# The normalising step of the layer norms between the layers: from VectorE to ScalarE, with the whole order of work planned anew

## Chip, cores and metric

One Trainium2 chip, 8 cores. Every core runs the same program on its own share of the data; the metric is the device time in microseconds of the slowest core, the median of several runs.

## What is computed

The input is 4 sequences of 1024 tokens of 128 features. Each pair of cores works on one sequence; both compute the first two stages in full, and each finishes half of the tokens. Cut to what matters here:

```python
# L0_attn: four pre-norm layers, causal attention with ALiBi, 16 heads of 8
for i in range(4):
    xn = layer_norm(x, ln1_w[i], ln1_b[i])
    x = x + mha(xn, mask, in_proj_w[i], in_proj_b[i], out_proj_w[i], out_proj_b[i])
    xn = layer_norm(x, ln2_w[i], ln2_b[i])
    h = jax.nn.gelu(xn @ ffn1_w[i].T + ffn1_b[i], approximate=False)
    x = x + (h @ ffn2_w[i].T + ffn2_b[i])
return layer_norm(x, final_w, final_b)
# around it, each stage with a residual and a plain norm
x = _layernorm(x + _L0_attn_ref(x, ...))
x = _layernorm(x + _L0_ffn_ref(x, ...))     # ternary gated FFN, 128 -> 512 -> 512 -> 512 -> 128
x = _layernorm(x + _L1_attn_ref(x, ...))    # differential attention
x = _layernorm(x + _L1_ffn_ref(x, ...))     # 8 experts, top 1
```

The step in question is (x - mean) * rstd, for each token, in the norms of the four layers, in the first norm of all, and in the final norm and the plain one behind the layers.

## The kernel before

**Tiles.** A token tile is 128 tokens (partitions) by 128 features. The 8 tiles of a sequence form three blocks of 4, 2 and 2 tiles. A "unit" is one block, one layer and one team of 4 heads; there are 48 causal units (four layers x three blocks x four teams, numbered 0 to 47) and 8 of the differential attention. For each unit TensorE computes the scores twice: with queries on partitions ("score", line 1173), of which VectorE takes the maximum (`maxima`, lines 1602 and 1608), and turned, with keys on partitions ("turned", line 1186), which ScalarE exponentiates (`exp`, line 1511); the probabilities then meet the values (`values`, line 1231). The maxima of a unit must reach the query buffer ahead of its turned scores: POOL splits them into two bf16 parts, TensorE turns them (line 1242), VectorE copies them out (`max_out`, line 1626, tile `maxT`), and a DMA on SP's queue writes them into the query rows (`max_rows`, line 981).

**Sides.** A "side" is what a block does between the attention of one layer and that of the next: turn the attention output, project, add the residual, norm "first", FFN (hidden, gelu, ffn2), add, norm "second", project q, k and v, split q and k into three bf16 parts, and load them by DMA into the attention's buffers (`load`, line 855, twelve issues, and one more for the position rows from the second layer on). Sides 0 to 2 are the first norm and projection; sides 3 to 14 are the three blocks of four layers. The last three also scale, add the residual and apply norm "third". A norm is a chain over two engines:

```python
stats   (DVE, one for each tile)  bn_stats
moments (DVE)                     bn_aggr for each tile, then var_eps = var + EPS
root    (POOL, line 1100)         rstd = var_eps ** -0.5
norm    (DVE, line 1683)          (x - mean) * rstd, one for each tile, for a "third" in place
```

There are 30 such chains and 80 tiles: 8 in the first norm, 64 in the layers, 8 in norm "third". The norms of the ternary stage and behind it (`t_norm`, `own_norm`) are other code.

**What sets the order.** `make_plan` lists every task with an engine, a cost, what it comes after, a rank and the semaphores that it signals; `Plan.run` places the tasks greedily by those costs and writes out an order for each engine, which the engines' blocks then follow, each in order. Seven PSUM banks are shared by scores and by the items of the sides. On TensorE scores are issued in fills of one or two, a pair on the two halves of the rows: two scores, two turned, or one of each. A task's cost or engine thus shifts the order on all five queues. Exp and gelu belong to different tables of ScalarE; a change is a table load.

**Behind the layers** comes the ternary stage, in two halves h of the tokens (lines 1341, 1351, 1362): gate and up, two 512 x 512 layers with gelu, w3, and a norm. The gates of h = 1 need `t_turn` (line 1255 with `x`), the turned output of norm "third" of sides 13 and 14, and ScalarE's copy of it (line 1523).

Of the kernel before, what the change touches and what calls it, by code (L numbers as in the profile page):

```python
# [7 lines left out]
ALU = mybir.AluOpType  # L8
ACT = mybir.ActivationFunctionType
# [3 lines left out]
P = 128  # L13
# [400 lines left out]
def make_plan(units, sides):  # L414
# [12 lines left out]
    def norm(who, which, nt, after, rank=1, spread=True):  # L427

        for t in range(nt):
            add("DVE", ("stats", who, which, t), 0.28, after, rank, signals=(f"stats{chain_of(who)}",))  # L430
        add("DVE", ("moments", who, which), 0.16 * nt + 0.25, [("stats", who, which, t) for t in range(nt)], rank,
            signals=(f"moments{chain_of(who)}",) * nt + (f"var{chain_of(who)}",))
        add("POOL", ("root", who, which), 0.4 + 0.15 * nt, [("moments", who, which)], 0, signals=(f"rstd{chain_of(who)}",))
        for t in range(nt):
            add("DVE", ("norm", who, which, t), 0.34, [("root", who, which)], rank, signals=(f"xhat{chain_of(who)}",))
        return [("norm", who, which, t) for t in range(nt)]
# [258 lines left out]
def build(nc, x_in, own_in, layer_wi, layer_wo, layer_f1, layer_f2, layer_cols, layer_rows,  # L695
# [4 lines left out]
    with ctx:  # L700
# [47 lines left out]
        var_eps = sb("var_eps", [P, QT])  # L748
        rstd = sb("rstd", [P, QT])
        v_augs = [sb(f"v_aug{i}", [P, QT, HEADS, HD + 1]) for i in range(2)]  # L750

# [200 lines left out]
        with nc.Block() as block:  # L952
# [85 lines left out]
            def _(g):  # L1038
# [58 lines left out]
                def root(k, which):  # L1097
                    a = sides[k]
                    g.wait_ge(C[f"var{a.chain}"], value(f"var{a.chain}", ("moments", k, which)))
                    nc.gpsimd.tensor_tensor(rstd[:, a.own], var_eps[:, a.own], neg_half[:, 0:a.nt], ALU.pow)\  # L1100
                        .then_inc(C[f"rstd{a.chain}"], 1)

                def rest(k, x_):
# [340 lines left out]
            def _(e):  # L1444

                def copy(k, name):
# [15 lines left out]
                    nc.scalar.activation(dst, src, ACT.Identity, bias=bias_, scale=scale_).then_inc(C["emptied"], 1)  # L1462

                def gelu(k):
                    a = sides[k]
# [107 lines left out]
                def expert_gelu(b, n, f):  # L1573
                    if n >= 2:
# [6 lines left out]
                group_of = [u.pv0 + i for u in units for i in u.last_group]  # L1581
                does = {"copy": copy, "gelu": gelu, "k_out": k_out, "part1": part1, "part2": part2, "exp": exp, "evac": evac,
                        "t_copy": tern_copy, "silu": silu, "g1": tern_gelu("h1", hidA, S_H1, N["g1"]),
# [9 lines left out]
            def _(v):  # L1593
# [75 lines left out]
                def moments(k, which):  # L1669
# [6 lines left out]
                    nc.vector.tensor_scalar(var_eps[:, a.own], mv[:, a.own, 1], EPS, None, ALU.add).then_inc(C[f"var{c}"], 1)  # L1676

                def norm(k, which, t):
                    a = sides[k]
                    c, at = a.chain, a.base + t  # L1680
                    dst = x[:, a.tile0 + t, :] if which == "third" else xhat[:, at, :]
                    v.wait_ge(C[f"rstd{c}"], value(f"rstd{c}", ("root", k, which)))
                    nc.vector.tensor_scalar(dst, x[:, a.tile0 + t, :], mv[:, at, 0:1], rstd[:, at:at + 1],
                                            ALU.subtract, ALU.mult).then_inc(C[f"xhat{c}"], 1)

# [211 lines left out]
                def expert_add(b, e):  # L1897
                    v.wait_ge(M["gate"], value("gate", ("e_gate", b)))
                    v.wait_ge(M["e_tmp"], value("e_tmp", ("e_tmp", b, e)))
                    for t in range(OWN * b, OWN * (b + 1)):  # L1900
# [3 lines left out]
                does = {"maxima": maxima, "found": found, "max_out": max_out, "copy_out": copy_out, "recip": recip, "add": add,  # L1904
                        "stats": stats_, "moments": moments, "norm": norm, "scale": scale, "scale2": scale2, "q_out": q_out,
                        "v_out": v_out, "rest": rest, "part3": part3, "mul": mul, "t_scale": tern_scale, "t_add": tern_add,
# [109 lines left out]
```

## Time and profile before

| | |
|---|---|
| median of 3 runs | 844.57 us (842.85 to 845.23) |
| profiled execution | 843.58 us |
| span of its slowest core (core 2) | 841.1 us; the eight cores 832.3 to 841.1 us |
| mean granted TensorE clock | 0.958 to 0.963 of full speed |
| attention stage of the four layers | about 45 to 566 us of the span |
| ternary stage | about 566 to 691 us |
| differential attention, experts | about 691 to 841 us |

Times in the rows below are microseconds from the span's start on core 2. PE is TensorE, PEld its weight loads (they overlap PE), DVE VectorE, ACT ScalarE, POOL GpSimd, SPq the queue of SyncE that issues the DMAs. "Busy" of PE is not PE at its peak, since matmuls are pipelined. The profiled execution took 843.58 us, 2.5 more than the span of its slowest core and 1.0 less than the median.

### The profile page before, as it was taken

The page shows a single profiled execution, that of the slowest core. Times are in us where ns is not written, and L with a number is a line of the kernel's source. Part 1 is how long each engine was busy: PE and PEld are TensorE (multiplying, and loading weights), DVE is VectorE, ACT ScalarE, POOL GpSimd, SP SyncE. Part 2 cuts the span into 40 slices and gives each one's busy share as a digit, 9 for nine tenths or more (in the row PEclk, how much of TensorE's full clock was granted, in tenths as well). Part 3 has the DMA queues.
Part 4 walks back from the last instruction along what each step waited for, and adds up shares of the span by engine and source line. Part 5 has one row for each costly group of instructions (what it writes and reads, how often), then busy time and mean ns, then how long its engine had stood idle before and what let it go on. Part 6 is the DMA issues. An engine that isn't in the chain of part 4 may idle for free.

```text
span 841.1 us, 22638 instructions; the slowest of 8 cores (832.3 to 841.1 us)
## 1 busy us (share of the span) xinstructions
PE 758.2 (90%) x7904; PEld 428.7 (51%) x7904; DVE 597.6 (71%) x1479; ACT 562.2 (67%) x1085; POOL 214.2 (25%) x336
## 2 busy tenths in 40 slices
PE   4579999999899999999899999988999479998996
PEld 3345555555455555545565555544553314343996
DVE  3679888998678886988787877932240489992443
ACT  2258778878898789788587988783331117879552
POOL 1224234314523334431523442230100101212000
PEclk9679999999999999999899999999999759999999
DMA  5445303100100210100201010020011310000000
GB/s 113 121 129 172 97 2 84 27 20 6 39 3 22 64 26 20 44 2 9 77 10 37 18 52 2 9 102 7 26 38 50 100 26 3 2 3 1 2 7 7
DMA packets 38488, 33.17 MB, mean 39 GB/s; under 512 B 6896, under 2 KB 33520, under 8 KB 38128
## 3 DMA queue, kind: packets, MB, share of 16 engines
q1 hardware_dynamic: 38384, 31.74, 13.7%
q8 instruction: 70, 1.15, 0.6%
q14 instruction: 34, 0.28, 0.1%
HBM read 16.23 MB, written 0.26 MB: 20 GB/s over the span
## 4 chain that ended last, share of the span: by engine, by line
PE 64%; DVE 9%; issue 9%; ACT 8%; SPq 6%; DMA 3%; POOL 1%; POOLq 0%; ACTq 0%; DVEq 0%
PE psum L1231 15%; PE psum L1173 10%; PE psum L1186 8%; DVE parts L1608 7%; PE psum L1351 7%; SPq L855 5%; ACT probs L1511 5%; PE psum L1284 4%; PE psum L1292 3%; PE psum L1202 3%; PE psum L1314 2%; PE psum L1418 2%; PE psum L1427 2%; DMA k_buf<-k_part 2%; PE psum L1341 2%
## 5 line engine op out<-in xcount | busy, mean ns | idle before, releaser
L1511 ACT ACTIVATE probs<-psum 128x512 f32<-128x512 f32 (+1 forms) x736 | 378.9, 587 | 91.2 <-PE psum L1186 44.0
L1608 DVE TENSOR_REDUCE parts<-psum 128x4 f32<-128x512 f32 (+1 forms) x704 | 400.6, 618 | 46.4 <-PE psum L1202 22.6
L1173 PE MATMUL psum<-k_buf,q_buf 64*128 64x512 bf16 (+3 forms) x896 | 212.3, 352 | 25.0 <-DMA q_buf<-q_part 7.5
L1186 PE MATMUL psum<-q_buf,k_buf 64*128 64x256 bf16 (+3 forms) x1408 | 201.2, 276 | 8.1 <-DMA q_buf<-maxT 4.5
L1231 PE MATMUL psum<-probs,v_aug 128*9 128x256 f32 (+3 forms) x2816 | 189.9, 383 | 5.4 <-ACT probs L1511 5.0
L1173 PEld LDWEIGHTS psum<-k_buf,q_buf 64*128 64x128 bf16 x896 | 66.1, 95 | 133.2 <-issue 42.7
L1202 PE MATMUL psum<-eye,later 64*128 64x128 bf16 (+1 forms) x1280 | 118.5, 210 | 0.0
L1058 POOL TENSOR_TENSOR o_rec<-o_sum,minus_one 128x8 f32<-128x8 f32 (+1 forms) x42 | 84.0, 2000 | 102.7 <-DVE o_sum L1635 102.5
L1202 PEld LDWEIGHTS psum<-eye,later 64*128 64x128 bf16 x1280 | 88.7, 97 | 21.2 <-issue 3.5
L1186 PEld LDWEIGHTS psum<-q_buf,k_buf 64*128 64x128 bf16 x1408 | 75.7, 95 | 45.7 <-ACT probs L1511 14.4
L1231 PEld LDWEIGHTS psum<-probs,v_aug 128*9 128x9 f32 x2816 | 59.7, 90 | 71.3 <-issue 17.6
L1602 DVE TENSOR_REDUCE parts<-psum 128x4 f32<-128x512 f32 (+1 forms) x96 | 53.7, 591 | 12.7 <-PE psum L1202 12.1
L1047 POOL CAST max_bf<-neg_max 128x8 bf16<-128x8 f32 (+1 forms) x56 | 11.0, 196 | 179.7 <-DVE neg_max L1618 179.7
L1578 ACT ACTIVATE k_buf<-psum,eb 128x256 f32<-128x256 f32 x64 | 26.6, 471 | 23.9 <-PE psum L1418 22.3
L1292 PE MATMUL psum<-f,hid 128*128 128x128 f32 x256 | 36.5, 286 | 2.5 <-ACT hid L1468 1.4
L1284 PE MATMUL psum<-xnT,f 128*128 128x256 f32 (+1 forms) x96 | 38.1, 504 | 0.0
L1648 DVE TENSOR_TENSOR x<-xb,psum 128x256 f32<-128x256 f32 (+1 forms) x24 | 12.1, 505 | 33.0 <-PE psum L1292 22.6
L1292 PEld LDWEIGHTS psum<-f,hid 128*128 128x128 f32 x256 | 31.1, 191 | 7.4 <-DVE parts L1608 2.9
L1100 POOL TENSOR_TENSOR rstd<-var_eps,neg_half 128x2 f32<-128x2 f32 (+1 forms) x30 | 24.2, 806 | 32.8 <-DVE var_eps L1676 31.3
L1518 ACT ACTIVATE o_sb<-psum 128x256 f32<-128x256 f32 (+1 forms) x56 | 25.3, 452 | 10.5 <-PE psum L1231 10.2
L1061 POOL TENSOR_TENSOR attn<-o_sum,o_rec 128x64 f32<-128x64 f32 (+1 forms) x56 | 18.7, 334 | 50.0 <-DVE o_rec L1640 46.7
L1511 ACT ACT_TABLE_LOAD x12 | 15.4, 1283 | 23.1 <-PE psum L1186 22.9
(153 smaller groups left out, 821.6 us busy)
## 6 DMA issues: line engine op xcount, KB each, us to landing
k_buf<-k_part SPq DMA_DIRECT2D x36, 128.0 KB, 2.4
q_buf<-q_part SPq DMA_DIRECT2D x60, 64.0 KB, 2.0
q_buf<-q_part SPq DMA_DIRECT2D x24, 128.0 KB, 2.5
k_buf<-k_part SPq DMA_DIRECT2D x48, 64.0 KB, 2.0
f<-in_layer_f SPq DMA_DIRECT2D x8, 256.0 KB, 3.3
th<-in_tern_h SPq DMA_DIRECT2D x2, 1024.0 KB, 6.6
f<-in_moe_w SPq DMA_DIRECT2D x8, 256.0 KB, 4.8
th<-in_moe_w SPq DMA_DIRECT2D x8, 256.0 KB, 3.2
```

The lines of the kernel that those rows point to most:

```text
L855: e.dma_start(buf[block::ROW_BLOCKS], src).then_inc(signal, 16)
L1058: nc.gpsimd.tensor_tensor(o_rec[:, p, 0:nt], o_sum[:, p, 0:nt, :, HD], minus_one[:, 0:nt, :], ALU.pow).then_inc(A["o_step"], 1)
L1173: mm = nc.tensor.matmul(b[:, col:col + m], queries_of(u)[rows, pair, r * P:(r + 1) * P], k_buf[rows, u.layer % 2, pair, kb * HALF:kb * HAL ...
L1186: mm = nc.tensor.matmul(b[:, col:col + w], k_buf[rows, u.layer % 2, pair, j * P:(j + 1) * P], queries_of(u)[rows, pair, c0:u.W], start=beg ...
L1202: return nc.tensor.matmul(dst, later[rows, turned, part, :], ones, start=False, stop=ends)
L1231: mm = nc.tensor.matmul(bank(PV_BANK)[32 * h:32 * h + HD + 1, c0:u.W], v_augs[u.layer % 2][:, j, TEAM * u.team + h, :], probs[:, (u.st0 + ...
L1284: nc.tensor.matmul(dst[:, 0:a.W], f1[:, a.ffn, f * P:(f + 1) * P], turned_of(a), start=True, stop=True)\
L1292: mm = nc.tensor.matmul(dst[:, token_cols(t)], hids[a.chain][:, f, token_cols(t)], f2[:, a.ffn, f, :], start=f == 0, stop=f == FT - 1)
L1351: mm = nc.tensor.matmul(dst, w[:, i, f * P:(f + 1) * P], src[:, i, tern_cols(h)], start=i == 0, stop=i == FT - 1)
L1511: nc.scalar.activation(probs[:, at % PROBS, 0:u.seen(i)], b, ACT.Exp).then_inc(A["exp_done"], 1)
L1602: taken = nc.vector.tensor_reduce(parts[:, r, h:h + 3:2, c:c + m // P], b[:, 0:2 * m].rearrange("p (h c k) -> p h c k", h=2, k=P), op=ALU. ...
L1608: taken = nc.vector.tensor_reduce(parts[:, r, h, c:c + m // P], b[:, col:col + m].rearrange("p (c k) -> p c k", k=P), op=ALU.max, axis=AX.X)
```

## The change

The step (x - mean) * rstd becomes x * rstd + shift with shift = -mean * rstd, computed by ScalarE as an Identity activation with a scale and a bias for each token. VectorE writes -mean behind var_eps (one small instruction for each chain, 30 in all), POOL multiplies it by rstd behind the root (30), and the 80 norm instructions go from DVE's queue to ACT's, at rank 0, which places them ahead of exps that are ready. The plan is run again with these costs.

```diff
-        add("DVE", ("moments", who, which), 0.16 * nt + 0.25, [("stats", who, which, t) for t in range(nt)], rank,
-            signals=(f"moments{chain_of(who)}",) * nt + (f"var{chain_of(who)}",))
-        add("POOL", ("root", who, which), 0.4 + 0.15 * nt, [("moments", who, which)], 0, signals=(f"rstd{chain_of(who)}",))
+        add("DVE", ("moments", who, which), 0.16 * nt + 0.36, [("stats", who, which, t) for t in range(nt)], rank,
+            signals=(f"moments{chain_of(who)}",) * nt + (f"var{chain_of(who)}",) * 2)
+        add("POOL", ("root", who, which), 0.6 + 0.15 * nt, [("moments", who, which)], 0, signals=(f"rstd{chain_of(who)}",) * 2)
         for t in range(nt):
-            add("DVE", ("norm", who, which, t), 0.34, [("root", who, which)], rank, signals=(f"xhat{chain_of(who)}",))
+            add("ACT", ("norm", who, which, t), 0.34, [("root", who, which)], 0, signals=(f"xhat{chain_of(who)}",))
...
+                    g.wait_ge(C[f"rstd{a.chain}"], value(f"rstd{a.chain}", ("root", k, which)) - 1)
+                    nc.gpsimd.tensor_tensor(shift[:, a.own], shift[:, a.own], rstd[:, a.own], ALU.mult).then_inc(C[f"rstd{a.chain}"], 1)
...
+                def norm(k, which, t):
+                    a = sides[k]
+                    c, at = a.chain, a.base + t
+                    dst = x[:, a.tile0 + t, :] if which == "third" else xhat[:, at, :]
+                    e.wait_ge(C[f"rstd{c}"], value(f"rstd{c}", ("root", k, which)))
+                    nc.scalar.activation(dst, x[:, a.tile0 + t, :], ACT.Identity, bias=shift[:, at:at + 1], scale=rstd[:, at:at + 1])\
+                        .then_inc(C[f"xhat{c}"], 1)
...
-                    nc.vector.tensor_scalar(dst, x[:, a.tile0 + t, :], mv[:, at, 0:1], rstd[:, at:at + 1],
-                                            ALU.subtract, ALU.mult).then_inc(C[f"xhat{c}"], 1)
+                    nc.vector.tensor_scalar(shift[:, a.own], mv[:, a.own, 0], -1.0, None, ALU.mult).then_inc(C[f"var{c}"], 1)
```

The number of table loads stays at 31. The order of the five queues changes from the first side on; the part from the differential attention to the end is as before. Three places follow, first as it stood, then as it stands.

**SP's queue about the loads of side 9** (layer 2's block 0 for layer 3: `q_part` and `k_part`, 512 columns) and the maxima of unit 34 (`maxT` 4x4x128). Before:

```order
L967 DMA q_buf<-in_q_extra 16x8x512
L855 DMA q_buf<-q_part 16x8x512 x3
L855 DMA k_buf<-k_part 16x8x512 x3
L855 DMA q_buf<-q_part 16x8x512 x2
L855 DMA k_buf<-k_part 16x8x512 x2
L981 DMA q_buf<-maxT 4x4x128
L855 DMA q_buf<-q_part 16x8x512
L855 DMA k_buf<-k_part 16x8x512
```

With the change:

```order
L968 DMA q_buf<-in_q_extra 16x8x512
L856 DMA q_buf<-q_part 16x8x512 x3
L856 DMA k_buf<-k_part 16x8x512 x3
L982 DMA q_buf<-maxT 4x4x128
L856 DMA q_buf<-q_part 16x8x512 x2
L856 DMA k_buf<-k_part 16x8x512 x2
L856 DMA q_buf<-q_part 16x8x512
L856 DMA k_buf<-k_part 16x8x512
```

The `maxT` row, that of unit 34, moves from behind ten loads of side 9 to behind six.

**ACT's queue at the end of the attention stage**, from side 13's gelu (`hid`) on. Before:

```order
L1468 ACT_TABLE_LOAD
L1468 ACTIVATE hid<-hid 128x1024
L1518 ACTIVATE o_sb<-psum 128x256
L1511 ACT_TABLE_LOAD
L1511 ACTIVATE probs<-psum 128x512 x12
L1511 ACTIVATE probs<-psum 128x384 x4
```

The last two rows come once more behind another `o_sb`, and then the table load of the gates. With the change, from the load of the exp table on (what follows is an `o_sb`, 13 exps and the table load of the gates):

```order
L1522 ACT_TABLE_LOAD
L1522 ACTIVATE probs<-psum 128x384 x4
L1522 ACTIVATE probs<-psum 128x512 x2
L1529 ACTIVATE o_sb<-psum 128x256
L1522 ACTIVATE probs<-psum 128x512 x3
L1472 ACTIVATE xhat<-x,shift,rstd 128x128 x2
L1522 ACTIVATE probs<-psum 128x512 x7
L1472 ACTIVATE x<-x,shift,rstd 128x128 x2
L1522 ACTIVATE probs<-psum 128x384 x4
L1522 ACTIVATE probs<-psum 128x512 x3
```

Two pairs of norms of side 13 now stand among the last exps, of which 36 instead of 32 come behind the last load of the exp table.

**PE's queue in the ternary stage**, from the last layer-two tiles of h = 0 (`th`) to the first of h = 1; `ident,x` first is `t_turn` of h = 1, then `p_turn` of h = 0. Before:

```order
L1351 MATMUL psum<-k_buf,th 128x512 x8
L1255 MATMUL psum<-ident,x 128x128 x4
L1362 MATMUL psum<-tw,probs 128x128 x16
L1341 MATMUL psum<-xnT,tw 128x512 x7
L1255 MATMUL psum<-ident,x 128x128 x4
L1341 MATMUL psum<-xnT,tw 128x512
L1375 MATMUL psum<-xnT,dwi 128x512 x2
L1383 MATMUL psum<-dwi,xnT 128x128 x4
```

With the change:

```order
L1354 MATMUL psum<-k_buf,th 128x512 x8
L1365 MATMUL psum<-tw,probs 128x128 x16
L1258 MATMUL psum<-ident,x 128x128 x4
L1344 MATMUL psum<-xnT,tw 128x512 x4
L1258 MATMUL psum<-ident,x 128x128 x4
L1344 MATMUL psum<-xnT,tw 128x512 x2
L1378 MATMUL psum<-xnT,dwi 128x512 x2
L1386 MATMUL psum<-dwi,xnT 128x128 x4
L1344 MATMUL psum<-xnT,tw 128x512 x2
L1354 MATMUL psum<-probs,th 128x512 x16
```

The turn of `ident,x` for h = 1 moves from ahead of w3 (`tw,probs`) to behind it, directly ahead of the gates that read it, and the last two up matmuls move from ahead of the differential projections (`dwi`) to the place directly ahead of h = 1's next layer.

## Rows read from the trace of the kernel before

**Rows 1.** Windows: stretch, length, busy us (instructions) by engine, granted clock, DMA share, GB/s.

```profile
45.00:566.00 521.00, 492.99 (x6139) 276.19 (x6138) 434.47 (x1069) 418.54 (x810) 179.88 (x262) 0.99 0.15 43
```

**Rows 2.** Waits, 45 to 566 us: us in total, times, longest.

```profile
PEld psum L1173 <- ACT probs L1511: 29.5, 62, 1.8
PEld psum L1173 <- DVE parts L1608: 21.1, 46, 0.9
```

**Rows 3.** Windows: block 2 of layer 1 (units 20-23), of layer 2 (units 32-35).

```profile
250.80:305.20 54.40, 51.89 (x684) 30.62 (x682) 47.20 (x121) 42.89 (x85) 17.57 (x27) 1.00 0.13 35
381.40:442.30 60.90, 56.95 (x697) 34.20 (x697) 50.83 (x129) 45.19 (x90) 20.39 (x31) 0.94 0.13 34
```

**Rows 4.** Timeline of SP's queue, 402 to 411 us: start, us, line, tiles, count.

```profile
402.46 1.88 SPq L855 DMA_DIRECT2D q_buf<-q_part  x3
...
407.62 1.25 SPq L855 DMA_DIRECT2D k_buf<-k_part  x2
408.92 0.56 SPq L981 DMA_DIRECT2D q_buf<-maxT  x1
```

**Rows 5.** Timelines of DVE and ACT, same stretch; brackets: idle before, releaser.

```profile
407.06 0.20 DVE L1626 COPY maxT<-psum 16x128 bf16<-16x128 bf16 x1
...
404.89 0.86 ACT L1511 ACTIVATE probs<-psum 128x384 f32<-128x384 f32 x2
...
411.70 0.60 ACT L1511 ACTIVATE probs<-psum 128x512 f32<-128x512 f32 x1 [3.19 <-PE psum L1186]
```

**Rows 6.** Windows: columns as in rows 1.

```profile
416.00:420.00 4.00, 4.00 (x27) 2.61 (x27) 2.34 (x6) 3.07 (x6) 0.07 (x1) 0.50 0.00 0
```

**Rows 7.** Groups by form: count, busy us, mean ns, idle before.

```profile
L1683 DVE TENSOR_SCALAR xhat<-x,mv,rstd 128x128 f32<-128x128 f32 x72 | 21.6, 348 | 3.8 <-POOL rstd L1100 3.7
...
L1676 DVE TENSOR_SCALAR var_eps<-mv 128x2 f32<-128x2 f32 x20 | 3.9, 194 | 0.7
...
L1739 DVE SCALAR_TENSOR_TENSOR probs<-psum,tcols,k_buf 128x512 f32<-128x512 f32 x8 | 5.9, 742 | 16.9 <-PE psum L1231 14.8 <-PE psum L1341 2.0
...
L1462 ACT ACTIVATE xnT<-psum,lcols 128x256 f32<-128x256 f32 x16 | 9.1, 571 | 6.4 <-PE psum L1255 6.4
L1500 ACT ACTIVATE k_part<-k 128x256 bf16<-128x256 f32 x8 | 3.3, 413 | 0.8 <-POOL k L1107 0.6
L1462 ACT ACTIVATE xnT<-psum 128x256 f32<-128x256 f32 x8 | 3.1, 390 | 3.3 <-PE psum L1255 3.3
L1500 ACT ACTIVATE k_part<-k 128x512 bf16<-128x512 f32 x4 | 2.5, 630 | 0.3 <-DVE k L1728 0.3
...
L1049 POOL TENSOR_TENSOR max_bf<-neg_max,max_bf 128x8 bf16<-128x8 f32 x40 | 8.2, 204 | 3.2
```

**Rows 8.** Timelines of DVE, POOL and ACT at the start.

```profile
10.37 1.10 DVE L1683 TENSOR_SCALAR xhat<-x,mv,rstd 128x128 f32<-128x128 f32 x4
...
12.23 0.70 POOL L1100 TENSOR_TENSOR rstd<-var_eps,neg_half 128x2 f32<-128x2 f32 x1 [5.54 <-DVE var_eps L1676]
...
12.80 0.78 ACT L1462 ACTIVATE xnT<-psum,lcols 128x512 f32<-128x512 f32 x1 [10.56 <-PE psum L1255]
```

**Rows 9.** Timeline of ACT: end of the attention stage; hidden copies of side 14.

```profile
546.88 1.28 ACT L1511 ACT_TABLE_LOAD   x1 [1.88 <-PE psum L1186]
...
557.70 7.45 ACT L1511 ACTIVATE probs<-psum 128x512 f32<-128x512 f32 x15
...
591.74 1.61 ACT L1462 ACTIVATE hid<-psum,lcols 128x256 f32<-128x256 f32 x4
```

**Rows 10.** Chain that ended last, 609 to 624 us: start, us, what.

```profile
609.09 0.14 issue
...
613.04 6.01 PE psum L1341 x14
619.05 0.44 PE psum L1255 x4
```

**Rows 11.** Timeline of ACT behind the last gelu of h = 0.

```profile
608.98 0.59 ACT L1523 ACTIVATE xnT<-psum 128x512 f32<-128x512 f32 x1
```

More of the change, by code:

```diff
@@ L749, in build @@
         rstd = sb("rstd", [P, QT])
+        shift = sb("shift", [P, QT])
         v_augs = [sb(f"v_aug{i}", [P, QT, HEADS, HD + 1]) for i in range(2)]
@@ L1581, in _ @@
                 group_of = [u.pv0 + i for u in units for i in u.last_group]
-                does = {"copy": copy, "gelu": gelu, "k_out": k_out, "part1": part1, "part2": part2, "exp": exp, "evac": evac,
+                does = {"copy": copy, "norm": norm, "gelu": gelu, "k_out": k_out, "part1": part1, "part2": part2, "exp": exp, "evac": evac,
                         "t_copy": tern_copy, "silu": silu, "g1": tern_gelu("h1", hidA, S_H1, N["g1"]),
@@ L1676, in moments @@
                     nc.vector.tensor_scalar(var_eps[:, a.own], mv[:, a.own, 1], EPS, None, ALU.add).then_inc(C[f"var{c}"], 1)
[L1678 to L1682, printed above, removed]
-                    nc.vector.tensor_scalar(dst, x[:, a.tile0 + t, :], mv[:, at, 0:1], rstd[:, at:at + 1],
-                                            ALU.subtract, ALU.mult).then_inc(C[f"xhat{c}"], 1)
+                    nc.vector.tensor_scalar(shift[:, a.own], mv[:, a.own, 0], -1.0, None, ALU.mult).then_inc(C[f"var{c}"], 1)
                 def scale(k):
@@ L1904, in _ @@
                 does = {"maxima": maxima, "found": found, "max_out": max_out, "copy_out": copy_out, "recip": recip, "add": add,
-                        "stats": stats_, "moments": moments, "norm": norm, "scale": scale, "scale2": scale2, "q_out": q_out,
+                        "stats": stats_, "moments": moments, "scale": scale, "scale2": scale2, "q_out": q_out,
                         "v_out": v_out, "rest": rest, "part3": part3, "mul": mul, "t_scale": tern_scale, "t_add": tern_add,
```

## The prediction

> **What bounds the kernel now.** I read the windows by stage first. In the attention stage of the four layers, 521 of the span's 841.1 us, PE is busy for 493.0 us, DVE for 434.5 (83%) and ACT for 418.5 (80%) [rows 1]. So PE sets the pace, and DVE and ACT, which free its banks, come close behind it and close to each other. The waits say the same: PE's weight loads for scores waited 29.5 us for ACT's exps and 21.1 us for DVE's maxima in this stage, never more than 1.8 us at a time [rows 2]. A step that goes from DVE to ACT thus goes from one engine that is not the bound to another that is not, and its direct worth is small. What can be large is the order, which is planned anew; so I looked next for places where the old order loses time, and then for places where the new one does.
>
> One such place stands out. Block 2 of layer 2 and block 2 of layer 1 do the same work, but the first takes 60.9 us and the second 54.4 [rows 3]. The timelines show why: SP issues ten loads of side 9 from 402.46 to 408.87 us (four rows, of which the first and the last stand here), and the DMA that brings unit 34's maxima comes behind them at 408.92 [rows 4], although DVE had written these maxima at 407.26 [rows 5]. No turned tile of unit 34 can start without them; ACT's exps stop at 405.75 and go on at 411.70 [rows 5]. Right behind this stall the granted clock of PE is 0.50 for a while, its lower level of 1.2 GHz, with PE busy all the time [rows 6]: the stall is paid twice. I take the difference of the two blocks, 6.5 us, as the price of both.
>
> **The change, part by part.** All prices are of the profiled execution (843.58 us, 1.0 under the median).
>
> *The instruction itself.* On DVE a norm takes 348 ns alone [rows 7], and 1.10 us for four in a row [rows 8], so about 0.27 each. ACT shows no such form. From below it is bounded by a plain copy out of SBUF: 413 ns for 256 columns and 630 for 512 make 0.85 ns a column, so about 0.30 us for 128. From above comes the price of operands for each partition: the same copy out of PSUM takes 571 ns with a scale and a bias column and 390 without, 181 ns more [rows 7]; together 0.485 us. I take this upper value for one alone, since the new norm has both columns. In a row it is less: four copies of 256 columns with one such column took 1.61 us, 0.40 each [rows 9]; less 0.11 for 128 columns and 0.09 more for the second operand give 0.38. A pair thus takes about 0.87 us on ACT.
>
> *The chain* gets two links: DVE's negation (0.19 us, as var_eps of the same size) and POOL's product, 0.20 us by the nearest row [rows 7]. In the middle of the stage a side has tens of us until its block is needed again, so I cost them at nothing there; without that cover it would be 0.4 us for each of the 30 chains.
>
> *Start.* ACT's new order puts the four norms of side 0 and the two of side 1 ahead of the copy of side 0, which started at 12.80. Side 1's root started at 12.23; four norms no longer stand ahead of it on DVE (1.10 us) and a negation does: 12.23 - 1.10 + 0.19 = 11.32. Root 0.70, hand-over 0.14 [rows 10], product 0.20, two norms 0.87: 13.2 us, so the copy comes **0.4 us later** [rows 8]. Bounds: 0, if the loads of side 0 end later anyway, and 0.8, if the chain's hand-overs take double.
>
> *The stall at unit 34.* In the new order only seven DMAs of side 9, not eleven, stand ahead of unit 34's maxima on SP's queue. I take **-6.5 us** [rows 3], bounds -6.5 and 0. Late next is ACT: it has the exps that no longer wait, and the norms as well.
>
> *ACT in the rest of the stage.* 66 of the 80 norms lie in this stage (8 come ahead of it, 6 behind). Four of them are the next term; 62 x 0.38 = 23.6 us are new work on ACT, 5.6% of its 418.5. DVE loses 66 x 0.27 = 17.8 us and gets 24 negations of 0.19: 13.2 us less, 3.0% of its 434.5 [rows 1]. If PE's waits for each engine grow and shrink in that proportion, that is 29.5 x 0.056 = 1.7 more and 21.1 x 0.030 = 0.6 less [rows 2]: **+1.1 us**. The cover is ACT's idle time of 102 us; bounds 0 and, if a third of the 23.6 shows, 7.9.
>
> *End of the stage.* Behind the table load at 546.88 ACT runs exps almost without a gap, 15 of them in 7.45 us [rows 9], while DVE has nothing left to do; the gates wait for the last of them. The two pairs of norms of side 13 stand in that stretch now: 4 x 0.38 = **+1.5 us**. Below: 0, if they fill waits such as the 1.88 us ahead of that table load [rows 9]. Above: 3.5, if the four exps more that now come behind the last exp table cost 4 x 0.50 as well.
>
> *Ternary stage.* Here PE is the chain, one matmul after another [rows 10]. The turn of norm "third" for h = 1 ran in a gap ahead of w3 and ACT copied it under w3 [rows 11]. Now it comes behind w3: 0.44 us for the turn [rows 10], 0.59 for the copy, while PE waits [rows 11], and two hand-overs of 0.14 make 1.3. And the last up matmuls now stand directly ahead of the next layer, which needs VectorE's product of the last: 0.74 [rows 7] and two hand-overs, 1.0. Together **+2.3 us**; bounds 1.3 (the product hidden) and 3.6 (a table load of 1.28 us [rows 9], once hidden under w3, shows as well).
>
> From the differential attention on the order is the same: 0.
>
> **Sum:** 0.4 - 6.5 + 1.1 + 1.5 + 2.3 = -1.2 us, so 842.4 for the profiled execution, and 844.57 - 1.2 = **843.4 us** against the median. A measurement of this kernel can tell about 0.3% (2.5 us) from no change; -1.2 is inside.
>
> **Rivals.**
> - *ACT has room.* It idles for 102 us of the stage; the norms fit in, and both ACT terms (1.1 and 1.5) vanish: 0.4 - 6.5 + 2.3 = -3.8, **840.8 us**. For it speaks that the two engines' loads end nearly as far apart as before (421 and 444 us, after 434 and 418), with their places exchanged. Against it: at the end of the stage ACT has nearly no gap. If the new order also removes one more stall like that of unit 34, half as long (3.3 us), it is 837.5.
> - *ACT becomes the bound* (slower). Norms are put ahead of ready exps, in groups of two and four; each group keeps a bank from PE for 0.9 us (a pair) to 1.6 (four). If a third of the 23.6 us shows instead of 1.1: -1.2 - 1.1 + 7.9 = +5.6, **850.2 us**. It ends slower than before by more than 0.3% once about 4.8 us, a fifth, show. For it speaks that the dearer engine gets the work (0.38 against 0.27 us); against it, that ACT is idle a fifth of the time. The Trainium skill (ScalarE: Activation LUTs, section Rules for kernel authors) gives additions and multiplications to VectorE and not to ScalarE; by that rule it comes out this way. The rows agree with its order of the two engines for this step [rows 7 to 9], though not that the slower one is on the path.
> - *The stall stays or moves* (slower). Seven issues of about 0.63 us still stand ahead of unit 34's maxima, 4.4 us, and the clock may fall again. Then the 6.5 us are not won: -1.2 + 6.5 = +5.3, **849.9 us**.
>
> **How the numbers follow.** The forecast (842.4 on the profiled run, 843.4 on the median) has a chance of 0.40, with a range of its own from 840 to 848: faster 0.12, same 0.21, slower 0.07. ACT has room: 0.32 (faster 0.28, same 0.04). ACT the bound: 0.17 (slower 0.16). The stall stays: 0.11 (slower 0.10; the last two have 0.02 of same between them). Together faster 0.40, same 0.27, slower 0.33. The range goes from 836 (the first rival with the second stall removed, 837.5, and the ternary term 1.0 smaller, at its bound) to 853 (the second rival, 850.2, with the start 0.4 and the ternary term 1.3 larger, at their bounds, and another us of ACT).
>
> **What would show it.** Right: ACT's norm rows at 0.45 to 0.5 us; DVE's busy time in the stage down by about 13 us and ACT's up by 25; no exp idle of over 3 us between units 33 and 34 and no clock of 0.50 there; `t_turn` of h = 1 behind w3, with PE idle for about 0.8 us ahead of the gates, and h = 1's next layer some 2 us later after the gates' start than now. Wrong: the attention stage longer although that stall is gone, with PE's waits for exps far above 29.5 us (ACT the bound); a maxima DMA again behind loads, with exps idle for 3 us or more and the clock at its lower level behind it (the stall moved); the end of the stage not later although its norms stand there (ACT has room).

## The result, and the profile after

The changed kernel takes 856.8 us (median); against the kernel before, run beside it, the ratio is 1.0145, with a 95% interval from 1.0115 to 1.0175. I had forecast 843.4 us and a range from 836 to 853: the time is outside it, on the slower side. Some executions are slower, with a lower clock on one die; the ratios and intervals here leave those out, the medians do not. The profiled execution took 854.62 us. Its page says at the top:

```profile
span 852.8 us, 22749 instructions; the slowest of 8 cores (844.8 to 852.8 us)
...
PE 763.6 (90%) x7904; PEld 424.2 (50%) x7904; DVE 581.7 (68%) x1429; ACT 590.2 (69%) x1165; POOL 220.4 (26%) x366
```

The span grew by 11.7 us. To see where, I compared the ends of the last exps of single units in both traces, and in the ternary stage the starts of two PE tasks:

| stretch | before | after | difference |
|---|---|---|---|
| start to the end of unit 3 | 77.4 | 77.2 | -0.2 |
| unit 3 to unit 33 | 328.4 | 339.0 | +10.6 |
| units 34 and 35 | 36.5 | 30.2 | -6.3 |
| unit 35 to unit 45 | 99.3 | 109.0 | +9.7 |
| units 46 and 47 | 24.5 | 18.0 | -6.5 |
| gates of h = 0 to the next layer of h = 1 | 57.6 | 62.1 | +4.5 |

Behind that nothing differs by more than 0.2. Of the last row 1.7 us are not the change's (see the ternary stage below). Below, "the stage" is the time from the last exp of unit 3 to that of unit 47 in the profiled execution: 488.7 us before, 496.2 after. Two pairs of kernels below share all rows up to there and differ in it by 1.8 and 4.6 us, so 5 us of a stage tell little by themselves. Each trace holds all eight cores, though, and in the median of their stages these pairs differ by 0.9 and 1.3; the table of experiments has it too. It is 486.6 us before and 495.1 after.

The stage of both kernels, as windows (columns as in rows 1), before and after:

```profile
77.40:566.10 488.70, 464.28 (x5773) 260.62 (x5772) 407.64 (x1006) 395.87 (x767) 169.73 (x248) 0.99 0.12 34
```

```profile
77.20:573.40 496.20, 464.63 (x5773) 253.74 (x5772) 396.54 (x964) 418.63 (x832) 174.23 (x272) 1.00 0.12 34
```

PE is as busy as before. What grew is its idle time, from 24.4 to 31.6 us.

The windows of the whole attention stage, as in rows 1, and of units 34 and 35:

```profile
43.90:573.40 529.50, 495.50 (x6139) 270.19 (x6138) 423.33 (x1027) 441.45 (x876) 184.38 (x286) 0.99 0.15 42
416.20:446.40 30.20, 27.48 (x395) 16.42 (x386) 24.95 (x66) 24.82 (x51) 9.19 (x17) 1.00 0.13 33
```

DVE has 11 us less to do and ACT 23 more [rows 1], about as forecast (13 and 25), and yet the stage is longer. In the second row the clock is 1.00, where it had fallen to 0.50 [rows 6]; behind unit 33 it fell on all eight cores of before, and on one of the change's. The timeline of SP's queue shows why:

```profile
407.20 1.88 SPq L856 DMA_DIRECT2D q_buf<-q_part  x3
409.12 3.09 SPq L856 DMA_DIRECT2D k_buf<-k_part  x3
412.26 0.58 SPq L982 DMA_DIRECT2D q_buf<-maxT  x1
412.88 1.19 SPq L856 DMA_DIRECT2D q_buf<-q_part  x2
```

The maxima of unit 34 now leave behind six loads of side 9, not ten [rows 4]. The timeline of ACT there, and the groups by form of the new instructions:

```profile
410.35 2.06 ACT L1522 ACTIVATE probs<-psum 128x512 f32<-128x512 f32 x4
412.41 0.88 ACT L1472 ACTIVATE xhat<-x,shift,rstd 128x128 f32<-128x128 f32 x2
413.19 2.20 ACT L1522 ACTIVATE probs<-psum 128x512 f32<-128x512 f32 x5
```

```profile
L1472 ACT ACTIVATE xhat<-x,shift,rstd 128x128 f32<-128x128 f32 x72 | 30.8, 495 | 14.9 <-POOL shift L1104 14.9
...
L1688 DVE TENSOR_SCALAR shift<-mv 128x2 f32<-128x2 f32 x20 | 3.2, 162 | 0.0
```

The 3.19 us without exps [rows 5] are gone. A norm takes 495 ns on ACT (I had 485), a pair 0.88 (0.87), a negation 162 ns. A pair stands here between exps without a gap on either side, and that is the rule: of the 24 groups of norms in the stage (norms in a row on ACT, 28.2 us), 24 have an exp or an output copy behind them without a gap, and 20 have ACT busy right ahead of them. The times of the semaphores tell when the exp behind a group could have started: 20 groups have one, 15 of these had it ready before they began, and only 2.5 of the 20.4 us of these 20 fall into time in which ACT would have idled.

### The profile page after: what moved, and what is told of

The parts are those of the page before. It is cut to its first block, busy times and chain, and to the rows that moved or that the text cites. A ratio compares the mean times of both kernels' runs of the same rounds, so it can differ in the third digit from the quotient of the medians.

```text
span 852.8 us, 22749 instructions; the slowest of 8 cores (844.8 to 852.8 us)
## 1 busy us (share of the span) xinstructions
PE 763.6 (90%) x7904; PEld 424.2 (50%) x7904; DVE 581.7 (68%) x1429; ACT 590.2 (69%) x1165; POOL 220.4 (26%) x366
## 4 chain that ended last, share of the span: by engine, by line
PE 62%; ACT 9%; issue 9%; DVE 8%; SPq 7%; DMA 4%; POOL 1%; ACTq 0%; POOLq 0%; DVEq 0%
PE psum L1234 15%; PE psum L1176 10%; PE psum L1189 7%; PE psum L1354 7%; SPq L856 6%; DVE parts L1619 6%; ACT probs L1522 5%; PE psum L1287 4%; PE psum L1295 3%; PE psum L1205 3%; DMA k_buf<-k_part 2%; PE psum L1421 2%; PE psum L1430 2%; PE psum L1317 2%; PE psum L1344 2%
## 5 line engine op out<-in xcount | busy, mean ns | idle before, releaser
L1176 PE MATMUL psum<-k_buf,q_buf 64*128 64x512 bf16 (+3 forms) x896 | 195.3, 351 | 29.3 <-DMA k_buf<-k_part 7.1
L1189 PE MATMUL psum<-q_buf,k_buf 64*128 64x256 bf16 (+3 forms) x1408 | 184.3, 275 | 6.1 <-DMA q_buf<-maxT 3.4
L1176 PEld LDWEIGHTS psum<-k_buf,q_buf 64*128 64x128 bf16 x896 | 60.1, 95 | 131.4 <-issue 40.3
L1205 PE MATMUL psum<-eye,later 64*128 64x64 bf16 (+1 forms) x1280 | 113.5, 210 | 0.0
L1189 PEld LDWEIGHTS psum<-q_buf,k_buf 64*128 64x128 bf16 x1408 | 68.7, 95 | 56.9 <-ACT probs L1522 21.8
L1234 PEld LDWEIGHTS psum<-probs,v_aug 128*9 128x9 f32 x2816 | 59.8, 90 | 73.4 <-ACT probs L1522 19.6
L1205 PEld LDWEIGHTS psum<-eye,later 64*128 64x128 bf16 x1280 | 84.3, 97 | 21.6 <-issue 3.1
L1589 ACT ACTIVATE k_buf<-psum,eb 128x256 f32<-128x256 f32 x64 | 26.6, 473 | 23.8 <-PE psum L1421 22.3
L1472 ACT ACTIVATE xhat<-x,shift,rstd 128x128 f32<-128x128 f32 x72 | 30.8, 495 | 14.9 <-POOL shift L1104 14.9
L1646 DVE COPY o_sum<-psum 128x72 f32<-128x72 f32 (+1 forms) x56 | 13.7, 244 | 33.1 <-PE psum L1253 32.9
L1354 PE MATMUL psum<-probs,th 128*128 128x512 f32 x64 | 30.0, 624 | 1.5 <-DVE probs L1743 1.5
```

Of the source, the lines that this page charges most:

```text
L1176: mm = nc.tensor.matmul(b[:, col:col + m], queries_of(u)[rows, pair, r * P:(r + 1) * P], k_buf[rows, u.layer % 2, pair, kb * HALF:kb * HAL ...
L1189: mm = nc.tensor.matmul(b[:, col:col + w], k_buf[rows, u.layer % 2, pair, j * P:(j + 1) * P], queries_of(u)[rows, pair, c0:u.W], start=beg ...
L1205: return nc.tensor.matmul(dst, later[rows, turned, part, :], ones, start=False, stop=ends)
L1234: mm = nc.tensor.matmul(bank(PV_BANK)[32 * h:32 * h + HD + 1, c0:u.W], v_augs[u.layer % 2][:, j, TEAM * u.team + h, :], probs[:, (u.st0 + ...
L1354: mm = nc.tensor.matmul(dst, w[:, i, f * P:(f + 1) * P], src[:, i, tern_cols(h)], start=i == 0, stop=i == FT - 1)
```

## The experiments

Two theories stood at first. **ACT**: its time shows where it holds back ready exps, my second rival. **Order**: the order, planned anew, is what costs. I added others as these fell. All ratios are to the kernel before, measured beside; times and stages are in this table:

| kernel | order | norms on | stage | stage, median of 8 cores | median time | ratio (95%) |
|---|---|---|---|---|---|---|
| before | before's | DVE | 488.7 | 486.6 | 844.57 | |
| the change | the change's | ACT | 496.2 | 495.1 | 856.80 | 1.0145 (1.0115 to 1.0175) |
| oldorder_act | before's | ACT | 501.7 | 500.2 | 860.84 | 1.0166 (1.0131 to 1.0200) |
| neworder_dve | the change's | DVE | 511.3 | 505.5 | 868.31 | 1.0269 (1.0236 to 1.0302) |
| chain_only | before's | DVE | 489.2 | 489.0 | 845.53 | 1.0018 (1.0006 to 1.0030) |
| dve_twice | before's | DVE, twice | 497.9 | 495.2 | 851.82 | 1.0089 (1.0072 to 1.0107) |
| probe_busy | before's | DVE, 66 spares on ACT | 494.3 | 494.1 | 853.36 | 1.0084 (1.0057 to 1.0112) |
| probe_idle | before's | DVE, 66 spares on ACT | 489.5 | 486.5 | 845.94 | 0.9999 (0.9984 to 1.0015) |
| oldorder_pool | before's | POOL | 518.1 | 514.1 | 872.22 | 1.0323 (1.0298 to 1.0348) |
| act_twice | the change's | ACT, twice | 524.4 | 522.4 | 882.13 | 1.0445 (1.0417 to 1.0474) |
| probe_after | the change's | ACT, and 80 spares | 524.1 | 521.3 | 883.71 | 1.0462 (1.0435 to 1.0490) |
| one_act | the change's | ACT, one for a side | 498.2 | 494.0 | 854.24 | 1.0127 (1.0105 to 1.0149) |
| split_groups | the change's, ACT's row apart | ACT | 503.1 | 502.1 | 861.93 | 1.0215 (1.0197 to 1.0234) |
| turn_first | the change's, w3 apart | ACT | 498.0 | 496.0 | 854.02 | 1.0095 (1.0074 to 1.0116) |
| late_norms | new | ACT | 492.9 | 493.3 | 852.65 | 1.0102 (1.0081 to 1.0124) |
| act_oldcosts | new | ACT | 497.2 | 497.0 | 852.54 | 1.0092 (1.0070 to 1.0114) |
| act_price | new | ACT | 485.2 | 483.8 | 842.82 | 0.9976 (0.9963 to 0.9990) |
| costs_only | new | DVE | 482.9 | 483.5 | 842.36 | 0.9971 (0.9952 to 0.9990) |
| costs_turn_first | costs_only's, w3 apart | DVE | 487.5 | 484.8 | 837.46 | 0.9903 (0.9884 to 0.9922) |
| dve_price | new | DVE | 488.2 | 485.4 | 843.16 | 0.9985 (0.9971 to 0.9999) |

**Order and engine, crossed.** In the changed kernel the plan is made by before's rules; then the norms change rows:

```diff
+        for task in [t for t in plan.order["DVE"] if t[0] == "norm"]:
+            plan.order["DVE"].remove(task)
+            plan.order["ACT"].insert(sum(plan.start[o] < plan.start[task] for o in plan.order["ACT"]), task)
```

> The instructions of the change in the order of before: the plan is made as before (norms on DVE), then each norm is taken out of DVE's row and put into ACT's at its planned time; PE's and SP's rows are those of before, row for row. Theory 'ACT' (my second rival: the norms on ACT are what costs, PE waits for exps): about 1% to 1.5% slower than before, 852 to 857 us, the attention stage 6 us longer or more. Theory 'order' (the new order costs, the instruction does not): within 0.4% of before, 841 to 847 us, and the turn of h = 1 ahead of w3 as before.

The converse is the kernel before with the change's plan and "DVE" and "ACT" exchanged in these lines.

> The converse: the instructions of before (norms on DVE, no negation, no second product) in the order of the change; the plan is made as the change makes it, then each norm is taken out of ACT's row and put into DVE's at its planned time; PE's and SP's rows are those of the change. Theory 'order': as slow as the change, 853 to 858 us, ratio 1.011 to 1.016 to before. Theory 'ACT': the stall at unit 34 is gone and ACT is not loaded, so 838 to 846 us, ratio 0.993 to 1.002.

Neither is faster than the change, and the stage of both is longer. Before's order with norms on ACT loses 13.0 us of the stage (13.6 in the median of the cores), as theory ACT has it; the change's order with norms on DVE loses 22.6 (18.9), which neither theory had. An order made for one engine serves the other badly. So the two can't be added up, and "the order alone" has no price. The waits of oldorder_act show part of its loss:

```profile
PE psum L1261 <- ACT xhat L1475: 6.3, 10, 1.0
...
ACT xhat L1475 <- POOL shift L1107: 3.5, 2, 2.3
```

PE waits 6.3 us for late xhat, which it did for none before, and ACT stands 3.5 us at a norm whose shift isn't there, with exps queued behind it. In the change these are 0.7 and 3.0: that much the new order repaired.

**The parts of the move, in before's order.** Only the two links, the norm still on DVE:

> Before, in before's order, with the change's two new links only: DVE negates the mean, POOL multiplies it by rstd, and the norm, still on DVE, uses the product (times rstd, plus shift) and waits for it. PE's, ACT's and SP's rows are those of before. Theory 'chain' (in a fixed order PE waits for each late xhat, and this is what the move costs): most of the 16.8 us that the move cost in this order, 852 us or more. Theory 'ACT' or 'both': the links cost the 24 negations of 0.19 us at most, 4.6 us in the stage, so 844 to 849 us.

The stage is 0.5 longer (2.4 in the median of the cores), the time 0.2%: the links cost little, if not quite nothing, as I had said. Next, each DVE norm twice, as a price for DVE:

> Before, in before's order, with every norm on DVE issued twice in a row (the first into a spare tile that nobody reads). It prices DVE as the doubled norms of the change priced ACT (25 us for 30 us of ACT's time): 66 more norms of 0.27 to 0.35 us lie in the attention stage, 18 to 23 us of DVE. Theory 'ACT alone' (only ACT is on the path there, DVE has cover): 844 to 849 us, 0.6% or less. Theory 'both' (whatever is put between ready tiles on ACT or on DVE shows nearly in full, and what is taken away comes back): 856 to 866 us.

8 us for 28.5 us of DVE (80 spares of 356 ns): neither theory's number. DVE has cover for some two thirds of it (in the doubled norms xhat comes later, too, so this is not DVE's time alone). Then pure time of ACT, at two sorts of places:

```diff
...
+                        nc.scalar.activation(spare[:, n % 4, :], ident[:, :], ACT.Identity, bias=lcols[:, 0, 0:1], scale=lcols[:, 0, 1:2])\
+                            .then_inc(C["spare"], 1)
...
```

> Before, in before's order, norms on DVE, and nothing else moved; ACT only gets 66 spare instructions of the norm's form (128x128, a scale and a bias column, from a constant tile into a tile that nobody reads or waits for) at the 66 places of the attention stage where the move in this order had put the norms, among ready exps. They are pure time of ACT, 28 to 31 us, without the chain and without relief for DVE. Theory 'ready exps' (ACT's time shows where it holds back exps whose scores stand ready): 15 to 25 us slower than before, 859 to 869 us. Theory 'cover' (my prediction: ACT's idle time takes most of it): 845 to 847 us.

> The same 66 spare instructions, but at 24 places of ACT's row ahead of which the trace of before shows ACT idle for 1.0 us or more (two to four in each, as many as fit). Theory 'ready exps': they fall into the idle time and cost nearly nothing, 843 to 848 us. Theory 'load' (what counts is ACT's total, wherever the work stands): as much as the other probe, 859 to 869 us.

In idle places the 66 cost nothing that can be told (0.9999). Among ready exps they cost 0.8%, 5.6 us of the stage (7.5 in the median of the cores): more than "cover" allowed and less than "ready exps". By the semaphores, where an exp stands behind the spares, 13.5 of their 13.7 us in probe_idle fall into time in which ACT would have idled, and 4.7 of 20.4 in probe_busy. So the place decides, and even at a bad place most of the time does not show (66 spares took 31.1 us). With 13.0 for the move, the rest probably lies in what the probes leave out, the late xhat and the waits for shift above; no run tests that part alone. To POOL, which has the time:

> Before, in before's order, with the norms on POOL instead (subtract and multiply in one instruction as on DVE, no new links); PE's, ACT's and SP's rows are those of before. POOL is busy for a third of the attention stage. Theory 'both': DVE's 17.8 us come back for the most part, 826 to 836 us. Theory 'ACT alone': DVE had cover, so 841 to 846 us. Should POOL's form take over 0.8 us, or the chain grow longer, it is 845 us or more.

The last clause came true. The group by form, and the wait:

```profile
L1111 POOL TENSOR_SCALAR xhat<-x,mv,rstd 128x128 f32<-128x128 f32 x72 | 56.6, 794 | 1.6
```

```profile
PE psum L1266 <- POOL xhat L1111: 15.7, 13, 3.5
```

A norm takes 794 ns on POOL, 348 on DVE [rows 7], and PE waits 15.7 us for it. This says nothing of DVE's cover.

**The norms' time in the change's order.** Twice the time, with and without a later xhat; then less time:

> The change, with every norm on ACT issued twice in a row (the first into a spare tile that nobody reads), every row of the other engines as in the change. It measures what 80 more such instructions (66 in the attention stage, 0.4 to 0.5 us each, 26 to 33 us of ACT) cost in this order. Theory 'ACT': at least as much again as the change cost, 865 us or more. Theory 'order': 1 to 5 us more than the change, 857 to 862 us.

> The change, with as many spare instructions of the norm's form right behind each group of norms on ACT as the group has norms (80 in all, 66 in the attention stage), from a constant tile into one that nobody reads. Against the doubled norms (25 us more than the change) it leaves out one thing: here xhat does not come later. Theory 'time' (in the change's order each us of ACT among ready exps shows): 870 us or more. Theory 'late xhat' (the doubled norms cost so much since PE waited for xhat, 11.1 us more in that stage): 862 to 870 us. Theory 'cover': below 860 us.

> The change with one ACT instruction for all tiles of a side in place of one for each: it normalises every tile with the scale and the shift of the side's first, so the numbers of the other tiles are left out, and 30 instructions of 256 or 512 columns take the place of 80 of 128. By the rows of plain copies (0.41 us for 256 columns, 0.63 for 512, and some 0.1 for the second column) that takes 0.3 us off each pair and 0.9 off each four: 12 us less on ACT in the attention stage, same order of every queue. Theory 'time': 6 to 12 us less than the change, 845 to 851 us. Theory 'order' (the loss lies in the new order, not in ACT's time): 854 to 857 us.

The first two agree (28 us of the stage for 25 us more of ACT's norms), so it isn't late xhat: in this order further time of ACT shows in full. But taking 11.6 us of ACT's norms away gave back 2.6 us of the median, with overlapping intervals, and nothing of the stage (1.1 in the median of the cores). So the change stands at a kink: its order leaves no room for more on ACT, and its own loss isn't the time of its norms. Theory ACT fell here for the change.

```diff
...
+            if row[behind][0] == "exp" and row[place - 1][0] == "norm":
+                row.insert(place, row.pop(behind))
...
```

> The change with the norms of a group spread on ACT's row, one exp between each two, where exps stand behind the group; all other rows as in the change. ACT's time is the same, but an exp waits behind one norm and no longer behind two or four, and xhat is complete 0.6 to 1.8 us later. Theory 'row' (a group in a row is longer than the free banks cover, single ones are covered): 3 to 8 us less than the change, 848 to 854 us. Theory 'time': the same as the change, within 2 us. Theory 'late xhat': slower than the change by 2 us or more.

Slower by 5 us than the change: "late xhat", for which PE waits 6.4 us in this stage and 0.7 in the change's. Splitting the groups gains nothing that outweighs this. Then the norms behind the exps in rank:

```diff
-            add("ACT", ("norm", who, which, t), 0.34, [("root", who, which)], 0, signals=(f"xhat{chain_of(who)}",))
+            add("ACT", ("norm", who, which, t), 0.42, [("root", who, which)], 6, signals=(f"xhat{chain_of(who)}",))
```

> The change, planned anew with one rule altered: the norms on ACT rank behind the exps (6 instead of 0) and are priced at 0.42 us instead of 0.34, so that they go where no exp is ready. Theory 'ACT' or 'both' (a norm costs what it holds back ready exps): most of the 13 us come back, 838 to 848 us, give or take what a new order does by itself. Theory 'chain': the norms come later still and PE waits longer for them, 860 us or more.

It missed, though the norms did go where no exp was ready: of its 37 groups with an exp behind them 5 had it ready as they began, and 13.7 of their 22.3 us fall into time in which ACT would have idled (2.5 of 20.4 in the change). The stage is still 4 to 7 us longer than before's. So in this order, too, norms that hold back ready exps are not what makes the stage long.

**The ternary stage.** The chain of the change, from w3 of h = 0 on (what follows `DVE probs` is the next layer of h = 1), and a window on the first layer of h = 0:

```profile
618.25 3.81 PE psum L1365 x32
622.06 0.45 PE psum L1258 x4
622.51 0.02 issue
622.53 0.61 ACT xnT L1534
623.14 0.14 issue
623.27 3.67 PE psum L1344 x8
...
631.71 1.73 PE psum L1344 x4
633.44 0.01 DVEq L1742
633.45 1.33 DVE probs L1743 x2
634.79 0.14 issue
634.92 2.38 PE psum L1354 x5
```

```profile
584.00:588.00 4.00, 4.00 (x6) 1.58 (x6) 0.00 (x0) 1.67 (x2) 0.00 (x0) 0.57 0.10 33
```

The turn and its copy cost 1.21 us ahead of the gates (1.3 forecast), the product 1.48 (1.0: there are two in a row). The other 1.7 us are the clock, near its lower level of 1.2 GHz for 4 us behind a gap of PE: eight matmuls took 5.20 us and not 3.51. They are not the change's doing. The same matmuls in the kernel before, on core 2, the slowest, and on core 4:

```profile
576.50:580.50 4.00, 4.00 (x15) 2.09 (x14) 0.00 (x0) 1.98 (x3) 0.00 (x0) 1.00 0.10 33
```

```profile
573.60:577.60 4.00, 4.00 (x8) 1.74 (x7) 0.00 (x0) 1.67 (x2) 0.00 (x0) 0.59 0.10 33
```

Six cores of before have the lower clock there, and seven of the change's; where it falls, the stretch from the gates is 1.4 to 1.7 us longer. The slowest core, which I read, happens to be without it before and with it after. At the same clock the change's stretch is 3.0 us longer.

One rule puts the turn back:

```diff
-            item(("w3", h, i), 2.35, [("g2", h, f) for f in range(FT)], ("t_scale", h, i), 3)
+            item(("w3", h, i), 2.35, [("g2", h, f) for f in range(FT)] + ([] if h else [("t_turn", 1)]), ("t_scale", h, i), 3)
```

> The change, with one rule added to the plan: w3 of h = 0 stands behind the turn of h = 1, as in before's row. Only the ternary stage's rows differ from the change's. If the two terms that I see in the chain of waits there (1.2 us of turn and copy behind w3, 1.5 us of two products ahead of h = 1's next layer) are what the order costs: 2 to 3 us less than the change, 853.5 to 855 us. If the later norms of ACT make PE wait for that turn in its old place instead: 855.5 to 857.5 us. The 1.7 us of the lower clock behind the first gates may go or stay either way.

2.8 us less by the medians. Its chain tells more:

```profile
617.80 0.69 ACT probs L1544
618.49 0.77 ACT x L1472 x2
619.26 0.14 issue
619.39 0.63 PE psum L1258 x4
620.02 3.57 PE psum L1365 x32
```

The last two norms stand behind the gelu on ACT, so w3 starts at 620.02 and not 0.14 us behind the gelu's end at 618.49: both terms are gone, and 1.4 us are lost anew. The lower clock stayed on this core, and on none of the seven others; at the same clock the stretch is 1.8 us shorter than in the change and 1.2 longer than before.

**Other orders.** Before with the change's two chain prices, without and with that rule:

> Before, with only two of the planner's numbers changed as the change does it (moments 0.36 instead of 0.25, root 0.6 instead of 0.4); every instruction and its engine as before, but planned anew (317 mixed pairs of score and turned tiles instead of 373). Theory 'order': a new order alone moves the time by the size that the change did, 0.5% or more either way. Theory 'ACT': within 0.4% of before, since no work moved.

> Before with the planner's two numbers changed (842.4 us, of which the attention stage was 6 to 9 us shorter than before's and the ternary stage nearly 5 longer) and the same rule on w3 and the turn of h = 1; norms on DVE. If the ternary stage's order is what took the gain back: 838 to 841 us, faster than both kernels. If it was only the clock there: 841 to 843 us.

The first gains 5.8 us in the stage (3.1 in the median of the cores) and loses 4.6 in the ternary stage, which has the change's order and, on the slowest core, the lower clock (2.9 at the same clock); the second has before's 57.6 us there and is 1% faster than before, **the fastest kernel of this study**. Then, all with the rule on w3, norms on ACT at the price that the trace shows, at the old chain prices, and norms on DVE at another price:

> The change with the rule on w3 and the turn of h = 1 (854.0 us) and one number of the planner altered: a norm on ACT is priced at 0.43 us, as measured, instead of 0.34. A new order with 324 mixed pairs of score and turned tiles where the change has 244. Theory 'placement' (norms on ACT cost some 10 us in any order that this planner makes): 849 to 859 us. Theory 'order' (the change hit a poor order; another one serves ACT as well as DVE): 838 to 846 us. If few mixed pairs are what makes that order poor: 844 us or less.

> The change with the rule on w3 and the turn of h = 1, and the planner's two chain numbers as before (moments 0.25, root 0.4): only the engine and rank of the norms differ from before's plan. A third order for norms on ACT, with 317 mixed pairs. Theory 'placement': 849 to 859 us. Theory 'order': it may fall anywhere from 838 to 860 us, as orders for DVE did not all come out alike.

> The kernel of 837.5 us (norms on DVE, the planner's two chain numbers of the change, the rule on w3) with the norm priced at 0.30 us instead of 0.34: a third order for norms on DVE, with 257 mixed pairs, nearly as few as the change's 244. Theory 'placement': 836 to 846 us, as the other orders for DVE. Theory 'mixed pairs' (few of them make an order slow): 850 us or more. Theory 'order': anywhere from 836 to 858 us.

act_price settles that the placement need not cost. It differs from turn_first (854.02 us) in the planner's price of a norm alone, so the instructions are the change's; 21 of its 23 groups of norms have an exp or a copy behind them without a gap, and only 2.9 us of 21.5 fall into time in which ACT would have idled; and it is no slower than before (0.9976). It lies among the orders for DVE with the same rule (837.46 and 843.16 us), not ahead of them. dve_price has nearly as few mixed pairs (a score and a turned tile issued together) as the change and is as quick as before: few of them alone do not make an order poor. The waits, first of the change from 44 to 573 us:

```profile
PEld psum L1176 <- ACT probs L1522: 31.6, 66, 1.3
...
PEld psum L1176 <- DVE parts L1619: 22.3, 43, 1.3
...
PEld psum L1189 <- ACT probs L1522: 14.3, 38, 0.9
...
PEld psum L1234 <- ACT probs L1522: 10.2, 33, 1.2
```

and of act_price from 44 to 563 us:

```profile
PEld psum L1176 <- ACT probs L1522: 26.9, 52, 1.1
...
PEld psum L1176 <- DVE parts L1619: 22.6, 42, 1.2
...
PEld psum L1189 <- ACT probs L1522: 10.0, 29, 0.9
...
PEld psum L1234 <- ACT probs L1522: 9.2, 30, 1.2
```

With the same work on ACT, PE waits 9.0 us less for exps, over scores (L1176) and turned tiles (L1189) together. That is not all of it, as the window of act_price's stage shows:

```profile
77.90:563.10 485.20, 458.42 (x5773) 254.66 (x5772) 393.43 (x964) 416.02 (x832) 173.95 (x272) 1.00 0.12 34
```

Against the change PE's idle time is 4.8 us less, and the same 5773 matmuls keep it busy for 6.2 us less. In the change the waits for DVE grew too [rows 2], though DVE had less to do.

## Why the prediction was wrong, step by step

- *The instruction and the links*: right (495 ns; a pair 0.88 us, four 1.64; the links 0.2% of the time).
- *The start, +0.4*: can't be told; the last exp of unit 3 falls anywhere from 73.4 to 78.3 us in the traces.
- *The stall at unit 34, -6.5*: right, -6.3, and the clock stayed up on the core read.
- *ACT in the rest of the stage, +1.1, and its end, +1.5*: **this failed.** The rest of the stage lost 13.8 us (10.6 + 9.7 - 6.5), not 2.6. At the end itself the norms stand among the last exps as forecast, but the last two units became shorter, as more of their scores had run ahead; so the two terms are one. The step was: "If PE's waits for each engine grow and shrink in that proportion". It priced two rows, scores that wait for exps and for maxima. The first grew about as forecast (29.5 to 31.6); the second grew by 1.2 where 0.6 less was forecast. Two rows that it left out grew more, the waits of turned tiles and of values for exps, together from 15.0 to 24.5. In the kernel before they were:

```profile
PEld psum L1186 <- ACT probs L1511: 7.1, 18, 0.9
```

```profile
PEld psum L1231 <- ACT probs L1511: 7.9, 20, 1.3
```

  The step took the order for the same apart from three places, and the waits for a property of the loads. The waits for DVE did not shrink with its load, and two orders with the same norms on ACT (the change's and act_price's) differ by 11 us in the stage.
- *The cover, ACT's 102 us of idle time*: there were such places (probe_idle), but the norms did not go to them; ACT's average said nothing of the places where they land. Nor are such places enough: in late_norms most of the norms' time is covered, and the stage is long all the same. In before's order the move costs 13.0, and 5.6 of these are pure time.
- *Ternary stage, +2.3*: right in kind, 2.7 for its two parts and 3.0 in all at the same clock, above the 2.3 and within the bounds. The 1.7 of the lower clock came with the core that was slowest, not with the change.

The rival "ACT becomes the bound", 850.2 us, was nearest, by luck: its price, norms that hold back ready exps, is shown in before's order (probe_busy), but in the change's own order two fifths less of the norms' time gave nothing clear back (one_act). The rule that it leaned on (the Trainium skill, ScalarE: Activation LUTs, Rules for kernel authors: multiplications and additions belong on VectorE) would have given the right sign. Yet act_price, with the norms on ACT, is no slower than before: by that run the rule is about the dearer instruction (495 against 348 ns), not about this kernel's bound. The rival that was missing is a poorer order as a whole: a planner that moves most rows of five queues gives an order of its own quality. Orders planned for norms on ACT had stages of 485 to 498 us, those for DVE 483 to 489 (484 to 497 and 483 to 487 in the median of the cores).

Open: what in the change's order makes it poor. The two with norms at 0.42 and 0.43 us have the shorter stages (492.9 and 485.2) than those with 0.34 (496.2 and 497.2), which suggests that the planner's low price did it; two orders of a kind don't show that, and the first also ranks the norms behind the exps.

## What to carry to other kernels

When a planner or scheduler makes the order anew, the new order can be the larger part of the change, as here: price it by crossing order and engine, and by a few more orders, before explaining the move. Idle time of an engine is cover only at the places where the work will stand: look at what is ready behind it there. A price in the planner is best the one that the trace shows; that this matters is suggested here, not shown.

## What was not expected of the hardware

GpSimd takes 794 ns for the norm of 128x128, one tile and two columns, though a product of the same size takes 407 on it (`attn`). The Trainium skill (GPSIMD Engine Reference, Engine selection) has element-wise work with one input there at roughly line rate; here it is 2.3 times DVE's 348 ns, and the measurement decides. The same gap of PE ahead of the same matmuls of the ternary stage was followed by a lower clock on some cores of a trace and by none on others: six of eight in before, seven of eight in the change, one of eight in turn_first. What decides it no run shows.
